# Own DRAM rows for the last two experts' results, and one queue for the earlier experts' chosen rows

### Which function is being tuned?

```
def _L0_ffn_ref(x, w_g, c_fc, c_proj):            # 8 experts, top 2, cap = 640 slots per expert
    logits = xt @ w_g
    top_v, top_i = jax.lax.top_k(logits, TOP_K)
    ...                                            # rank of each token in its expert; over cap: dropped
    exp_batches = jnp.einsum('tec,td->ecd', sec_mask, xt)
    h = jax.nn.gelu(jnp.einsum('ecd,edf->ecf', exp_batches, c_fc), approximate=False)
    exp_out = jnp.einsum('ecf,efd->ecd', h, c_proj)
    out = cb_weight.reshape(T, N_EXP * cap) @ exp_out.reshape(N_EXP * cap, d)
x = x + _L0_attn_a_ref(_layernorm(x), ...)
x = x + _L0_ffn_ref(_layernorm(x), ...)
x = x + _L0_attn_b_ref(_layernorm(x), ...)
x = x + _L0_ffn_ref(_layernorm(x), ...)
```

### Which lines change?

The DRAM tensor of chosen rows grows from 32 to 64 tiles of 128 rows: 32 as before for experts 0 to 5, 16 for expert 6 and 16 for expert 7. A token can choose an expert once at most, so there its row is the token number, made by three small VectorE operations. All rows, the new ones too, are cleared first. SyncE alone loads the 32 shared tiles once the first six experts' scatters have landed; SyncE and ScalarE share the loads of expert 6's and then of expert 7's rows (`last_got`). VectorE's `mix_early` adds the two choices and the residual for all chunks, then expert 6's rows are added, then expert 7's. The products of each pass's last expert are handed over one row tile at a time, in five PSUM banks.

More of the change, by code:

```diff
@@ L43 @@
 KT = 2 * NT
+LT = KT + 2 * NT
 ROW = D + 2
@@ L106, in program @@
         slots_x = [nc.dram_tensor(f"slots_x{k}", [NE * CAP, ROW], F32).ap() for k in range(2)]
-        chosen_y = [nc.dram_tensor(f"chosen_y{k}", [KT * P, D], F32).ap() for k in range(2)]
+        chosen_y = [nc.dram_tensor(f"chosen_y{k}", [LT * P, D], F32).ap() for k in range(2)]
         rows_x = sb("rows_x", [P, KT, ROW])
@@ L168, in program @@
             got = sb("got", [P, KT, D], F32, m)
+            last_got = sb("last_got", [P, 2, NT, D], F32, m)
+            ids_f = sb("ids_f", [P, NS], F32, m)
+            second_id = sb("second_id", [P, NS], F32, m)
             projf = got[0:3 * GR, 0:NT, :].rearrange("p (g t) d -> p g (t d)", g=NG)
@@ L223, in program @@
         got_in = [sem(f"got_in{c}") for c in range(NB)]
-        mix_first = sem("mix_first")
+        last_in = [[sem(f"last_in{n}_{c}") for c in range(NB)] for n in range(2)]
+        mix_first, mix_base = sem("mix_first"), sem("mix_base")
+        id_step = sem("id_step")
         pstklo_ready = sem("pstklo_ready")
@@ L249, in program @@
         shifts_past = lambda n: NB * (n == 4)
+        row_parts = lambda s: ((0, 2), (2, NS)) if s % NE < NE - 1 else tuple((i, i + 1) for i in range(NS))
+        parts_past = lambda s: 2 * s + (NS - 2) * (s // NE)
+        bank_of = lambda s, n: 6 + n if s % NE < NE - 1 else (6, 7, 0, 1, 2)[n]
         moments_o = ps[:, 5, 0:2 * TB].rearrange("p (t m) -> p t m", m=2)
@@ L339, in experts @@
                 for c in range(NB):
-                    j = TB * c
-                    sp.dma_start(got[:, j:j + TB, :],
-                                 chosen_y[k][j * P:(j + TB) * P, :].rearrange("(j p) d -> p j d", p=P)
-                                 ).then_inc(got_in[c], 16)
+                    for j in (TB * c, NT + TB * c):
+                        sp.dma_start(got[:, j:j + TB, :],
+                                     chosen_y[k][j * P:(j + TB) * P, :].rearrange("(j p) d -> p j d", p=P)
+                                     ).then_inc(got_in[c], 16)
+                for n in range(2):
+                    sp.wait_ge(ye_out[n], 16 * NS * (NE // 2) * (k + 1))
+                    for c in range(NB):
+                        j = TB * c
+                        sp.dma_start(last_got[:, n, j:j + 2, :],
+                                     chosen_y[k][(KT + n * NT + j) * P:(KT + n * NT + j + 2) * P, :].rearrange(
+                                         "(j p) d -> p j d", p=P)).then_inc(last_in[n][c], 16)
             experts(0)
@@ L481, in experts @@
                     pool.wait_ge(stk_ones, 2)
-                pool.wait_ge(y_clear, 2 * 16 * KT // 4)
+                pool.wait_ge(y_clear, 2 * 16 * LT // 4)
                 for e in range(NE):
@@ L487, in experts @@
                     for i in range(NS):
-                        if i in (0, 2):
-                            pool.wait_ge(ye_ready, 2 * s + 1 + i // 2)
+                        if e == NE - 1:
+                            pool.wait_ge(ye_ready, parts_past(s) + i + 1)
+                        elif i in (0, 2):
+                            pool.wait_ge(ye_ready, parts_past(s) + 1 + i // 2)
                         pool.indirect_dma_start(
                             out=chosen_y[k], out_offset=bass.IndirectOffsetOnAxis(ap=y_to[:, b, i:i + 1], axis=0),
-                            in_=ye[:, b, i * D:(i + 1) * D], in_offset=None, bounds_check=KT * P - 1,
+                            in_=ye[:, b, i * D:(i + 1) * D], in_offset=None, bounds_check=LT * P - 1,
                             oob_is_err=False).then_inc(ye_out[b], 16)
@@ L606, in experts @@
                     if s >= 2:
-                        act.wait_ge(ye_ready, 2 * (s - 1))
+                        act.wait_ge(ye_ready, parts_past(s - 1))
                     act.activation(slot_w[:, b, :], xe[:, b, :, D + 1], ACT.Tanh, scale=0.5).then_inc(share_ready, 1)
@@ L613, in experts @@
                         if f == 0 and s >= 2:
-                            act.wait_ge(ye_mm, 2 * (s - 1))
+                            act.wait_ge(ye_mm, parts_past(s - 1))
                         act.activation(hT[:, b, f, :].rearrange("p (a n) -> p a n", a=2),
@@ L617, in experts @@
                                        ACT.Gelu).then_inc(h_ready, 1)
[L618 to L621, removed]
-                for c in range(NB):
-                    j = NT + TB * c
-                    act.dma_start(got[:, j:j + TB, :],
-                                  chosen_y[k][j * P:(j + TB) * P, :].rearrange("(j p) d -> p j d", p=P)
-                                  ).then_inc(got_in[c], 16)
+                for n in range(2):
+                    act.wait_ge(ye_out[n], 16 * NS * (NE // 2) * (k + 1))
+                    for c in range(NB):
+                        j = TB * c + 2
+                        act.dma_start(last_got[:, n, j:j + 2, :],
+                                      chosen_y[k][(KT + n * NT + j) * P:(KT + n * NT + j + 2) * P, :].rearrange(
+                                          "(j p) d -> p j d", p=P)).then_inc(last_in[n][c], 16)
             act.wait_ge(const_made, 1)
@@ L964, in _ @@
                     clamp(c + 2)
+            def mix_early(k, c):
+                dve.wait_ge(got_in[c], 32 * (k + 1))
+                first = flat(got[:, TB * c:TB * c + TB, :])
+                dve.tensor_tensor(first, first, flat(got[:, NT + TB * c:NT + TB * c + TB, :]),
+                                  ALU.add).then_inc(mix_first, 1)
+                dve.wait_ge(mix_first, k * NB + c + 1)
+                rows = flat(xres[:, TB * c:TB * c + TB, :])
+                dve.tensor_tensor(rows, rows, first, ALU.add).then_inc(mix_base, 1)
+            def mix(k, n, c):
+                dve.wait_ge(last_in[n][c], 32 * (k + 1))
+                dve.wait_ge(mix_base, 2 * k * NB + n * NB + c + 1)
+                rows = flat(xres[:, TB * c:TB * c + TB, :])
+                dve.tensor_tensor(rows, rows, flat(last_got[:, n, TB * c:TB * c + TB, :]),
+                                  ALU.add).then_inc(mixed if n else mix_base, 1)
             def experts(k):
@@ L991, in experts @@
                     dve.wait_ge(xe_in[b], 16 * (s // 2 + 1))
-                    dve.tensor_copy(y_to[:, b, :], xe[:, b, :, D].bitcast(I32)).then_inc(y_to_ready, 1)
+                    if e < NE - 2:
+                        dve.tensor_copy(y_to[:, b, :], xe[:, b, :, D].bitcast(I32)).then_inc(y_to_ready, 1)
+                    else:
+                        dve.tensor_copy(ids_f[:], xe[:, b, :, D].bitcast(I32)).then_inc(id_step, 1)
+                        dve.wait_ge(id_step, 3 * (2 * k + b) + 1)
+                        dve.tensor_scalar(second_id[:], ids_f[:], float(TOK), -float(TOK), ALU.is_ge,
+                                          ALU.mult).then_inc(id_step, 1)
+                        dve.wait_ge(id_step, 3 * (2 * k + b) + 2)
+                        dve.tensor_scalar(ids_f[:], ids_f[:], float((KT + b * NT) * P), None, ALU.add).then_inc(id_step, 1)
+                        dve.wait_ge(id_step, 3 * (2 * k + b) + 3)
+                        dve.tensor_tensor(y_to[:, b, :], ids_f[:], second_id[:], ALU.add).then_inc(y_to_ready, 1)
@@ L993, in experts @@
                     dve.wait_ge(y_to_ready, s + 1)
-                    for n, (i0, i1) in enumerate(((0, 2), (2, NS))):
-                        dve.wait_ge(ye_mm, 2 * s + n + 1)
+                    for n, (i0, i1) in enumerate(row_parts(s)):
+                        dve.wait_ge(ye_mm, parts_past(s) + n + 1)
                         dve.tensor_tensor(ye[:, b, i0 * D:i1 * D].rearrange("p (i d) -> p i d", d=D),
-                                          ps[:, 6 + n, 0:(i1 - i0) * D].rearrange("p (i d) -> p i d", d=D),
+                                          ps[:, bank_of(s, n), 0:(i1 - i0) * D].rearrange("p (i d) -> p i d", d=D),
@@ L998, in experts @@
                                           slot_w[:, b, i0:i1].unsqueeze(2).broadcast_to((P, i1 - i0, D)),
                                           ALU.mult).then_inc(ye_ready, 1)
[L1001 to L1008, removed]
@@ L1281, in experts @@
                         turn_in(e + 1)
-                    for n, (i0, i1) in enumerate(((0, 2), (2, NS))):
-                        if s:
-                            pe.wait_ge(ye_ready, 2 * s - 1 + n)
+                    for n, (i0, i1) in enumerate(row_parts(s)):
+                        if s and n < 2:
+                            pe.wait_ge(ye_ready, parts_past(s) - 1 + n)
                         for i in range(i0, i1):
@@ L1288, in experts @@
                                     pe.wait_ge(h_ready, s * NF + f + 1)
-                                ins = mm(ps[:, 6 + n, (i - i0) * P:(i - i0 + 1) * P],
+                                ins = mm(ps[:, bank_of(s, n), (i - i0) * P:(i - i0 + 1) * P],
                                          hT[:, b, f, i * P:(i + 1) * P], cproj_sb[:, e, f, :],
```

### What does the profiler show before the change?

One profiled execution on the slowest core, in us unless ns is written; L12 is line 12 of the kernel. 1 busy time (PEld: TensorE's weight loads), 2 busy tenths in 40 slices (PEclk: granted clock), 3 DMA queues, 4 the chain that ended last, 5 costly groups with the idle time before them and its releaser, 6 DMA issues.

```text
span 561.0 us, 6660 instructions
## 1 busy us (share of the span) xinstructions
PE 392.6 (70%) x2204; PEld 256.3 (46%) x2204; DVE 289.1 (52%) x679; ACT 239.8 (43%) x360; POOL 248.6 (44%) x289
## 2 busy tenths in 40 slices
PE   4768676556540599999078999778676309999950
PEld 1354343333230388888045333234343207888840
DVE  6466788888622021411285999867767201222203
ACT  2476554343240243232136998774945212323210
POOL 5077766889644946464331000001441641555550
PEclk9969888656655599999669999976967558999985
DMA  4237382880047221210524444500100121121108
GB/s 123 82 89 252 119 271 80 254 243 21 25 141 225 72 68 56 71 56 27 136 62 99 99 99 96 182 1 5 34 24 14 43 82 28 55 80 53 52 31 224
DMA packets 45748, 52.94 MB, mean 94 GB/s; under 512 B 6417, under 2 KB 28561, under 8 KB 45713
## 3 DMA queue, kind: packets, MB, share of 16 engines
q1 hardware_dynamic: 36304, 41.73, 25.7%
q0 software_dynamic: 4608, 8.47, 4.4%
q10 hardware_dynamic: 4800, 2.30, 1.6%
HBM read 26.11 MB, written 21.12 MB: 84 GB/s over the span
## 4 chain that ended last, share of the span: by engine, by line
PE 43%; DVE 11%; issue 7%; DMA 5%; ACT 4%; POOL 3%; POOLq 0%; ACTq 0%; DVEq 0%
PE ps L1129 39%; DVE feat L1055 4%; POOL slots_x L442 3%; DMA got<-chosen_y 2%; PE ps L1265 2%; DMA slots_x<-rows_x,put_at 1%; ACT expo L718 1%; DMA xe<-slots_x 1%; DMA chosen_y<-ye,y_to 1%; POOL chosen_y L490 1%; PE ps L1222 1%; ACT L718 1%; DVE stats L854 1%; ACT xnT L507 1%; PE ps L1374 0%
## 5 line engine op out<-in xcount | busy, mean ns | idle before, releaser
L442 POOL DMA_INDIRECT slots_x<-rows_x,put_at x64 | 63.1, 986 | 149.6 <-DVE put_at L902 131.4
L490 POOL DMA_INDIRECT chosen_y<-ye,y_to x80 | 78.2, 977 | 85.6 <-DVE ye L996 63.9
L615 ACT ACTIVATE hT<-ps 128x640 f32<-128x640 f32 x64 | 45.1, 704 | 98.7 <-issue 62.0
L1055 DVE SCALAR_TENSOR_TENSOR feat<-expo,ps 128x1024 f32<-128x1024 f32 x64 | 76.9, 1218 | 11.9 <-ACT expo L718 9.8
L1129 PE MATMUL ps<-xeT,cfc_sb 128*128 128x320 f32 x256 | 75.9, 452 | 1.8 <-DVE xeT L974 1.8
L718 ACT ACTIVATE expo<-ps,minus_one 128x1024 f32<-128x1024 f32 x64 | 70.2, 1114 | 13.3 <-PE ps L1129 9.5
L1129 PE MATMUL ps<-cproj_sb,hT 128*128 128x128 f32 x640 | 74.6, 275 | 0.3
L1129 PEld LDWEIGHTS ps<-cproj_sb,hT 128*128 128x128 f32 x640 | 73.0, 192 | 0.9 <-ACT hT L615 0.6
L974 DVE COPY xeT<-ps 128x640 f32<-128x640 f32 x16 | 13.2, 825 | 99.5 <-PE ps L1265 56.5
L1129 PEld LDWEIGHTS ps<-xeT,cfc_sb 128*128 128x128 f32 x256 | 47.9, 200 | 24.0 <-ACT hT L615 6.5
L433 POOL TENSOR_TENSOR read<-state,qT 128x512 f32<-128x512 f32 x32 | 40.9, 1279 | 22.9 <-DVE state L823 16.5
(11 more groups left out here) (201 smaller groups left out, 594.4 us busy)
## 6 DMA issues: line engine op xcount, KB each, us to landing
decay<-k_rows SPq DMA_DIRECT2D x32, 256.0 KB, 4.7
stk<-part SPq DMA_DIRECT2D x96, 64.0 KB, 2.0
slots_x<-empty_rows SPq DMA_DIRECT2D x16, 325.0 KB, 6.0
xe<-slots_x SPq DMA_DIRECT2D x16, 325.0 KB
chosen_y<-empty_rows SPq DMA_DIRECT2D x16, 256.0 KB
cfc_sb<-in_L_ffn_c_fc SPq DMA_DIRECT2D x2, 2048.0 KB, 8.9
got<-chosen_y SPq DMA_DIRECT2D x8, 256.0 KB, 5.5
got<-chosen_y ACTq DMA_DIRECT2D x8, 256.0 KB, 6.4
```

Of the source, the lines that this page charges most:

```text
L442: pool.indirect_dma_start(out=slots_x[k], out_offset=bass.IndirectOffsetOnAxis(ap=put_at[:, c, kk, t:t + 1], axis=0), in_=rows_x[:, kk * N ...
L490: pool.indirect_dma_start(out=chosen_y[k], out_offset=bass.IndirectOffsetOnAxis(ap=y_to[:, b, i:i + 1], axis=0), in_=ye[:, b, i * D:(i + 1 ...
L615: act.activation(hT[:, b, f, :].rearrange("p (a n) -> p a n", a=2), ps[:, 2 + 2 * (f % 2):4 + 2 * (f % 2), 0:HALF], ACT.Gelu).then_inc(h_r ...
L1055: dve.scalar_tensor_tensor(out=feat[:, g % 4, :], in0=expo[:, g % 3, :], scalar=1.0, in1=flat(ps[:, pair, :]), op0=ALU.min, op1=ALU.max).t ...
```

### What were the times without the change?

| what | us |
|---|---|
| time, median of 3 runs | 561.44 (560.64 to 562.64) |
| the profiled execution: its time / its span | 562.72 / 561.0 |
| VectorE (DVE) busy | 289.1 (52%) |
| TensorE (PE) busy | 392.6 (70%) |
| ScalarE (ACT) / GpSimd (POOL) busy | 239.8 / 248.6 |
| scatters of `ye` to `chosen_y`, GpSimd, 80 | 78.2, 977 ns each |

### What did the forecast say?

The prediction took each pass's serial tail, ended by VectorE's row of adds, as the bound. Its terms, 5 + 1.9 + 1.4 = 8.3 us off 561.44, gave 553.1 us, range 549.5 to 557.5.

### What happened to the run time?

Faster: a run takes 1.6% less time than it did.

The changed kernel takes 553.28 us (median of 4 runs, 552.31 to 553.71) against 561.53 us (560.64 to 562.64), 8.3 us less; the ratio of the runs is 0.984 with a 95% interval of 0.982 to 0.987. The profiled executions took 553.21 and 562.72 us; the one of before lies 1.2 us above its median, so their spans, 551.5 and 561.0 us, differ by 9.5 us, a little more than the medians do.

The account below looks back on a forecast made before the run.

Parts of the forecast that it names:

- this mechanism: Second pass's tail: all loads but the last expert's 1 MB leave it, and early adds fill VectorE's idle stretch.
- the row of adds: VectorE at each pass's end: adds at about 0.72 us each, run back to back, were counted to set the end.
- The tail of the second pass: From TensorE's finish to the last store: last store at 555.3 or 556 us, 5 us off.
- the issue of the loads: Second pass's tail: single-tile handover starts the last five scatters about 1.1 us earlier, load issue at 545.7 us.
- sixteen VectorE adds in a row: Second pass's tail: 16 adds instead of 8, first 12 from 541.0 to 549.6, VectorE ending at about 552.5 us.
- The first pass, first chunk: End of first pass: first chunk complete at 277.3 instead of 279.14 us, 1.9 us off.
- thirteen adds in a row: First pass, VectorE: thirteen adds from 267.9, the last multiplication's end, to 277.3 us.
- The later chunks: First pass: three chunks each need one add less between statistics and normalization, 2.2 us, of which 1.4 counted.
- The clears: Ahead of the first pass's experts: 16 added clearing stores, eight issued until about 180 us, counted as nothing.
- The prediction's way to the other side: Added clears hold the scan's loads and first slot load, about 6 us each: 565 us; chance of slower 0.05.
- The id arithmetic: Before the last two experts' products: three small operations that fit in, nothing counted.

Follow-up runs that it names:

- a second series of runs: The changed kernel run again without edits, beside variants and the kernel before: 553.95 us, ratio to before 0.985, 9.0 us less.
- another run of the same first pass: The changed kernel without the four additions of expert 6's rows in the second pass, their loads kept: 551.77 us, ratio to before 0.979.
- five more runs with the added clears: The changed kernel again and four variants of it: 553.95, 557.21 (handover undone), 576.91 (early loads held back), 551.77 (expert 6's second-pass adds out), 554.45 us (three first-pass adds more).
- the one more without them: The kernel before with only the single-tile handover of the last expert's products added: 557.57 us, ratio to before 0.990.
- one variant: The changed kernel without expert 6's additions in the second pass: 551.77 us, ratio to before 0.979.
- the other four variants: Changed kernel with handover undone 557.21, early loads held back 576.91, three more first-pass adds 554.45 us; kernel before with handover alone 557.57 us.

### Why was the prediction right, and where its terms were off?

**The main cause.** The time fell from 561.5 to 553.3 us because the first six experts' rows are loaded, and for the greater part added, while the last expert is still computed and scattered; 1 MB of loads and four additions depend on the last scatter instead of 2 MB and eight. The changed kernel with nothing but those early loads held back until the last scatter had landed took 576.9 us. The prediction had this mechanism, and its time, 553.1 us, and range, 549.5 to 557.5 us, hold. Some of its terms were off in both directions, and it took the row of adds for what sets the end of each tail, where the loads behind the last scatter do. That its sum meets the difference of the medians to a tenth is luck: the traces have 9.3 us, and a second series of runs gave 9.0.

**The tail of the second pass: predicted 5 us off, measured 5.55 (6.1 in a second execution).** Counted from the start of the last expert's products, it went from 25.64 to 20.09 us. Up to the issue of the loads: 11.48 to 10.15, so 1.33 less (predicted 1.1), the work of the tile-by-tile handover. From there to the end of the last add: 11.39 to 6.96, 4.43 less, the work of the early loads and adds. From there to the end of the last store: 2.77 to 2.98.

**What ends that tail was predicted wrong.** The prediction let sixteen VectorE adds in a row, at 0.72 us each, set the last add's end, 17.1 us behind the start of the products, with the loads just hidden. The last add did end at 17.1 us, but that is luck: the adds took 0.60 to 0.73 us from start to start, VectorE caught up, and it waited 0.22 and 1.12 us for the loads. The chain is last scatter, 2.28 us to its landing, issue, 4.72 us to the last load's landing, one add, one store. With four of the adds taken away in the second pass this tail stayed at 19.84 us, and VectorE waited 2.29 and 1.06 us for the loads. The next microsecond there lies in GpSimd's five scatters in a row (5.2 us from the start of the first to that of the last), the 1 MB and the two landings, not in VectorE's adds. The Trainium skill, page "DMA: Bandwidth & Descriptors", section "Anatomy of one DMA — SWDGE (gpsimd) path", puts the fixed part of such a transfer at about 2.0 us; the 2.28 us from the start of this 64 KB scatter to its landing are near that. In the first pass the same took 2.46 us, and 2.99 us in another run of the same first pass, so the page's constant is the least to count with here.

**The first pass, first chunk: predicted 1.9 us off, measured 3.0.** This is a term that was mis-sized. Counted from the start of the last expert's products, the chunk was complete at 16.85 us before and 13.85 after. The prediction had thirteen adds in a row at 0.72 us each, 9.4 us. Its 0.72 us came from pairs in which the second add reads the first one's result (in the changed kernel 536.68 to 537.41, 0.73 us from start to start). An add that needs nothing of the one before it starts after 0.60 to 0.61 us, before that one's record of 0.69 us ends (537.41 to 538.02; five adds in 3.09 us). Thirteen of both kinds take 8.4 us, and they start 5.26 us behind the start of the products, while the prediction started them at 5.6, at the end of the old multiplication of three tiles. That would make 13.7 us. The last 0.17 us is a wait, so here too a load ends the row: the last scatter landed 2.46 us after its start, the first load of expert 7's rows 2.81 us later, and one add followed. In another run with the same first pass both landings came later and the wait was 0.81 us.

**The later chunks: predicted 1.4 us off, measured 0.7.** The change takes one add from each of three chunks. Only the one between the first chunk's statistics and its normalization lies on the path: the next layer's first transposes came 3.7 us earlier relative to the last expert's products, 3.0 plus that add (0.7), and the stretch from them to the first feature product stayed at 20.9 us. With an add put back into each of the three places, the first one made the way from the complete chunk to the transposes 0.6 us longer. Of the stretch behind them, what is not TensorE's own work stayed at 3.6 us, with two more adds in it. Behind the first transposes the chain is TensorE's and ScalarE's, and VectorE waits there for what ScalarE copies.

**The clears cost nothing, as predicted.** Sixteen clearing stores were added, 4 MB. The eight behind the weight load made the queue of stores run until 181.4 us (161.65 + 19.79); the first slot load waits for the slot scatters until 185.66 and was issued at 185.44 before. The prediction's way to the other side, 565 us, put the clears on the path for about 6 us in each of two places. The experts start at 188.47 us instead of 188.34; the traces of five more runs with the added clears have 187.5 to 189.0 and, where the clock was lower between 60 and 120 us (0.67 instead of 0.78), 191.3; the one more without them has 189.2.

**The id arithmetic cost nothing, as predicted:** VectorE still waits for TensorE ahead of expert 6's first multiplication by the share (0.27 us where 0.88 were).

**The handover of the last expert's products tile by tile** is worth about 3 us of the 9.3 in the two tails: alone on the kernel before it took 1.0 and 1.7 us off them (557.6 us), undone in the changed kernel it put back 1.5 and 1.1 to 1.7 us (557.2 us). Each of these is one trace, and the same code differed by up to 0.7 us there.

**Sum.** The traces give 3.7 us for the first pass and 5.55 for the second, 9.3 in all, where the prediction had 3.3 and 5. The medians differ by 8.3 us, and the interval of the ratio is 7.5 to 9.9 us, which holds both.

### What carries over to other kernels?

Where a scatter through DRAM must land as a whole before anything may be read back, give the last writers rows of their own, read the rest early, and do the sum of the rest in the idle stretch: what stays behind the last landing is what costs, and the extra bytes are free only as long as they move while something else sets the path. The same rows, adds and handover without the early loads were 14 us slower than no change. When a row of an engine's instructions is counted against a transfer, take the distance from start to start, for dependent and for independent neighbours apart, and work out both ends before saying which one sets the time.

### What did the runs show of the hardware?

One queue or two made no difference in rate that shows. In the kernel before, both queues had loads under way from 551 to 555 us, at 285 to 294 GB/s. With the early loads held back, ScalarE's queue still moved packets until about 559 us, and from there to 564.7 SyncE's queue alone moved 289 to 292 GB/s. The Trainium skill, page "DMA: Bandwidth & Descriptors", section "Issuing engines are not separate DMA queues", says that transfers of all issuing engines run on the same 16 DMA engines and that several issuers save only issue time; the rates agree. Rates in 40 slices of 541 to 561 us, the kernel before, and of 551 to 573 us, the kernel with the loads held back:

```profile
GB/s 63 0 96 0 0 96 0 97 0 0 97 0 0 34 139 213 265 342 345 324 294 290 285 294 290 290 291 291 293 341 341 220 45 288 253 1 174 293 57 0
```

```profile
GB/s 0 0 14 111 209 345 346 309 292 292 287 291 291 290 291 291 290 291 291 290 290 289 292 290 292 282 123 1 0 0 0 130 288 271 301 285 286 290 56 0
```

TensorE's granted clock differed between executions in stretches whose instructions are the same, and moved them by several microseconds. The stretch from the second pass's first slot scatter to its first turning took 70.7 to 75.0 us, at a mean granted clock of 0.67 of full speed where it was 70.9, 0.64 where it was 71.7 and 0.61 where it was 74.8 (the clock has two levels, 1.2 and 2.4 GHz, so a lower mean is more time at the lower one); one execution of the changed kernel reached the first experts 2.9 us later than the other, at 0.67 instead of 0.78 between 60 and 120 us. Whether an edit in a tail can set such a stretch for good or whether it falls by chance stays open: the changed kernel's two traces, that of before and that of one variant had the same middle to about 0.2 us, and the other four variants another.
